# A chunk's first accumulator leaves PSUM through VectorE in place of ScalarE

**Profile.** The page is one execution under the profiler, slowest core; times in us unless marked ns, Lnnn a source line. Parts: engine busy times, 40 slices in busy tenths (PEclk is TensorE's granted clock), DMA queues, the critical chain, the costliest instruction groups (busy, mean ns, idle before and its releaser), DMA issues.

```text
span 528.1 us, 6718 instructions
## 1 busy us (share of the span) xinstructions
PE 476.9 (90%) x2562; PEld 417.0 (79%) x2562; DVE 365.5 (69%) x421; ACT 245.1 (46%) x333; POOL 258.3 (49%) x212
## 2 busy tenths in 40 slices
PE   2969326959999999999989999999999999999996
PEld 2969315838888888888878888888888887888985
DVE  4041428885986977887677797877787779657651
ACT  4040413573456544745454456554644474535330
POOL 6777770887887878687607770787100000000000
PEclk9999999989999999999999999999999999999998
DMA  8941035545543463454434444444333243324100
GB/s 319 372 162 7 6 78 158 134 109 134 148 134 92 121 162 79 131 139 108 111 103 116 121 120 124 121 119 122 107 116 116 83 148 116 97 86 126 38 2 0
DMA packets 36004, 61.86 MB, mean 117 GB/s; under 512 B 7162, under 2 KB 10874, under 8 KB 35716
## 3 DMA queue, kind: packets, MB, share of 16 engines
q1 hardware_dynamic: 29316, 59.61, 35.1%
q0 software_dynamic: 6656, 1.82, 6.0%
HBM read 56.29 MB, written 5.12 MB: 116 GB/s over the span
## 4 chain that ended last, share of the span: by engine, by line
PE 85%; DVE 4%; DMA 4%; ACT 3%; issue 2%; SPq 1%; DVEq 0%; ACTq 0%
PE psA L380 9%; PE psA L381 9%; PE psB L383 9%; PE psB L384 9%; PE psB L385 9%; PE psA L382 9%; PE psO L404 7%; PE psO L407 7%; PE psO L406 6%; PE psX L360 3%; PE psO L329 2%; DMA R<-XD 2%; PE psO L330 2%; DMA XD<-X 1%; DMA w2raw<-in_w2c 1%
## 5 line engine op out<-in xcount | busy, mean ns | idle before, releaser
L316 POOL DMA_INDIRECT E<-in_table,idx x208 | 258.1, 1241 | 112.8 <-issue 77.1
L654 DVE TENSOR_TENSOR Qb<-R,S 117x1024 f32<-117x1024 f32 x96 | 117.1, 1220 | 36.8 <-PE psB L385 21.4
L505 ACT CAST QHb<-Qb 117x1024 fp32r<-117x1024 f32 x96 | 100.9, 1051 | 75.9 <-DVE Qb L654 75.6
L660 DVE TENSOR_TENSOR QLb<-Qb,QHb 117x1024 fp32r<-117x1024 f32 x96 | 116.7, 1225 | 15.2 <-ACT QHb L505 14.9
L380 PE MATMUL psA<-QHb,AH 117*128 117x512 f32 x192 | 77.0, 401 | 10.7 <-DVE QLb L660 10.7
L381 PE MATMUL psA<-QLb,AH 117*128 117x512 f32 x192 | 75.7, 394 | 0.0
L383 PE MATMUL psB<-QHb,BH 117*128 117x512 f32 x192 | 75.6, 394 | 0.0
L384 PE MATMUL psB<-QLb,BH 117*128 117x512 f32 x192 | 75.4, 393 | 0.0
L385 PE MATMUL psB<-QHb,BL 117*128 117x512 f32 x192 | 75.3, 392 | 0.0
L382 PE MATMUL psA<-QHb,AL 117*128 117x512 f32 x192 | 75.3, 392 | 0.0
L511 ACT ACTIVATE A<-psO,shift,scale 128x256 f32<-128x256 f32 x56 | 31.4, 563 | 51.5 <-PE psO L407 51.1
(11 more groups left out here) (129 smaller groups left out, 847.9 us busy)
## 6 DMA issues: line engine op xcount, KB each, us to landing
R<-XD SPq DMA_DIRECT2D x96, 234.0 KB
S<-XD SPq DMA_DIRECT2D x64, 234.0 KB
XD<-X SPq DMA_DIRECT2D x32, 156.0 KB
R<-XD SPq DMA_DIRECT2D x64, 78.0 KB
E<-in_table,idx POOLq DMA_INDIRECT x208
w2raw<-in_w2c SPq DMA_DIRECT2D x3, 832.0 KB, 6.7
w1raw<-in_w1c SPq DMA_DIRECT2D x3, 832.0 KB, 11.4
d1raw<-in_W SPq DMA_DIRECT2D x1, 2048.0 KB, 19.7
```

The lines of the kernel that those rows point to most:

```text
L316: pool.indirect_dma_start(E[p][:, f, :], None, table, bass.IndirectOffsetOnAxis(ap=idx[:, t, f:f + 1], axis=0), element_offset=f * V * SW) ...
L505: copy(grouped(c, g, QHb, QHs)[:, :, :], grouped(c, g, Qb, Qs)[:, :, :]).then_inc(qh_done, 1)
L654: tt(grouped(c, g, Qb, Qs)[:, :, :], R[u][:, :].rearrange("p (a x) -> p a x", a=1).broadcast_to([KR, w, CW]), S[c % 2][:, 0:w, :], ALU.mul ...
L660: tt(grouped(c, g, QLb, QLs)[:, :, :], grouped(c, g, Qb, Qs)[:, :, :], grouped(c, g, QHb, QHs)[:, :, :].bitcast(fp32), ALU.subtract).then_ ...
```

**Old kernel.**

| what | value |
| --- | --- |
| time, median of 3 runs | 530.28 us (528.62 to 530.97) |
| profiled execution: time | 529.87 us |
| profiled execution: span | 528.1 us |
| TensorE busy | 476.9 us, 90% of the span |
| VectorE busy | 365.5 us, 69% |
| ScalarE busy | 245.1 us, 46% |
| GpSimd busy | 258.3 us, 49% |
| chain that ended last | PE 85%, DVE 4%, DMA 4%, ACT 3%, issue 2%, SP queue 1% |

**Computes.**

```python
x_embeds = emb_W[fld, discrete_x]                                  # 1024 x 26 x 16
h = concat([x_embeds.reshape(B, -1), dense_x]);  # three layers: relu(bn(h @ W + b)), 1024, 512, 256 wide
x0 = concat([x_embeds, dense_x[:, :, None] * dense_proj], axis=1)  # 1024 x 39 x 16
xj = x0
for W in (cin_W0, cin_W1, cin_W2):
    cin_out = einsum('bcd,bnd,fcn->bfd', xj, x0, W)
    p_list.append(cin_out.sum(axis=-1))
    xj = cin_out
cin_logits = concat(p_list, axis=1) @ cin_out_W + cin_out_b
return linear_logits + dnn_logits + cin_logits
```

**Patch.** VectorE takes over the wait for a chunk's last matmul group and the copy of psA to x1. It performs them at the head of chunk_sum, and ScalarE goes on directly to the rounding of the next group.

```diff
--- before.py
+++ after.py
@@ -541,12 +541,6 @@
                         for layer, m0, mt in PIECES:
                             if kind == "out" and which[1:] == [layer, m0 + mt - 1]:
                                 high_activations(which[0], layer, m0, mt)
-                act.wait_ge(grp_done, 4 * n + 4)
-                if n and (n - 1) % NG:
-                    act.wait_ge(acc_done, 3 * ((n - 1) // NG) + (n - 1) % NG)
-                elif n:
-                    act.wait_ge(xy_done, n)
-                copy(x1[:, :], psA[n % 2][:, :]).then_inc(x1_done, 1)
                 if n + 2 < NC:
                     round_high(n + 2, n + 2, 0)
 
@@ -662,6 +656,12 @@
 
             def chunk_sum(n):
                 c, g = n % NCH, n % NG
+                dve.wait_ge(grp_done, 4 * n + 4)
+                if n and (n - 1) % NG:
+                    dve.wait_ge(acc_done, 3 * ((n - 1) // NG) + (n - 1) % NG)
+                elif n:
+                    dve.wait_ge(xy_done, n)
+                copy(x1[:, :], psA[c % 2][:, :]).then_inc(x1_done, 1)
                 dve.wait_ge(x1_done, n + 1)
                 stt(acc[:, :] if g == 0 else x1[:, :], psB[c % 2][:, :], prm[:, CO:CO + 1], x1[:, :],
                     ALU.add, ALU.mult).then_inc(xy_done, 1)
```

**Effect.** Change in run time: +0.67%.

The kernel after the change took 534.6 us, the median of 5 runs (532.93 to 535.22), against 530.97 us before in the same session. The ratio is 1.0067, with a 95% interval of 1.0034 to 1.0099, so it is slower by about 3.6 us. The profiled execution took 535.22 us, with a span of 533.4 us.

A forecast was written before the change was run, and what follows sets the result against it. The prediction took TensorE to bound the kernel. Its terms, 0.65 + 1.3 + 0.4 - 1.15 + 0.1 = +1.3 us on 530.3, were shaded slightly down to 531.2 us, with a range of 529.0 to 533.4 us.

The forecast's parts named there:

- What bounds the kernel: TensorE bounds it from about 88 to 522 us; its only notable waits there are for EX, 8.7 us in two.
- The other tile boundaries: Margins of nearly nothing to 1 us, and similar waits that hide most of a copy: together +0.4 us.
- First boundary: The sum at 111.15 us starts without a wait, in the chain to the 6.4 us wait: TensorE resumes 0.65 us later.
- Second boundary: At 163 us, EX has 0.2 us margin; a 0.45 us wait hides part of 3 x 0.65 us, some 1.3 us remains.
- Fourth boundary: At 263.36 us ScalarE copies late; with VectorE copying, its next step starts about 1.15 us sooner, shortening the 2.3 us wait.
- The copy and the end: A VectorE copy of 512 columns takes 0.65 us; at the end one copy replaces the other, +0.1 us.
- The deduction for ScalarE: The forecast was shaded slightly below its sum of +1.3 us on 530.3 because freed ScalarE rounds sooner.
- one way to a slower kernel: Nothing hides the copies, the late one yields no gain, four boundaries slip by 0.65 to 1.8 us each: about 534 us.

**Why the prediction was wrong.**

**The main cause.** The kernel became slower because VectorE's copy, 0.684 us in the median, stands in VectorE's fixed order ahead of results that TensorE waits for at a few places. Giving VectorE an extra copy while ScalarE kept its own made the kernel slower by about 5.3 us (536.99 against 531.68 us); leaving the copy out on both engines made it faster than before by about 3.8 us (527.89 us). Three copies alone, those at the ends of chunks 23, 24 and 25, cost 1.9 us by the medians and 2.4 us by the ratio, of the 3.6 us; 27 others together cost nothing that can be measured (ratio 1.001, 0.9988 to 1.0032), as a loss and a gain among them cancel. The two copies left, in chunks 0 and 1, were not moved alone.

**What bounds the kernel: half right, and here the prediction failed.** It said that the change counts only where it moves EX, the embeddings that ScalarE spreads once a tile for TensorE to transpose, and at the very end. There was another wait that it passed over: the dense network's first layer (L404) stops for the low part of its input, which VectorE forms behind the sum of chunk 25. The page before shows that wait as 1.3 us before L404, with "issue" in place of a releaser. After the change it was 2.09 us against 1.25, and TensorE was 0.85 us later by it. The same layer, which serves two tiles at a time, cost 0.23 us for the preceding pair at 333.5 us, where the kernel before did not stop. The label hid VectorE; the program's semaphores show it.

**The other tile boundaries: mis-sized.** The prediction gave the boundaries other than the first, second and fourth +0.4 us together, as a wait of VectorE would hide most of a copy at each. The trace shows 0.23 us at the third and 0.71 us at that of tile 7, 0.9 us in all. At tile 7 such a wait, 0.45 us, does hide most of the copy just ahead. But VectorE works without a gap from the copy of the chunk before that, so 0.69 us and about 0.24 us arrive together, and EX, ready at 432.97 us before for a matmul at 433.18, had 0.2 us to spare. With the two waits of the first layer, the term is 2.0 us in place of 0.4.

**The clock: not foreseen.** Behind the longer wait the granted clock was 0.50 (1.2 GHz) for 3.4 us, which made TensorE 1.5 us later in that execution. The stretch at half clock behind the wait at 117 us also cost 1.0 us more than before. How much of the median this explains stays open: with three copies moved, an equally long wait of 2.12 us was followed by full clock. Runs with like mean clocks differ by about 2.6 us: before, 14 runs at 0.986 have a median of 532.1 us, and after, the three runs at 0.985 to 0.987 have one of 534.8 us. This speaks for the waits carrying most of the 3.6 us and the clock some of the rest; it does not show it, as the two groups come from different sessions and a mean does not tell where the clock was low.

**First boundary: right.** Predicted was that TensorE resumes 0.65 us later, as the sum ahead of EX starts without a wait. EX came 1.79 us later, of which 1.07 us was a transfer that came later in that execution, and 0.7 us the copy. Other runs bear this out: from the start of that chunk's last product to the matmul that waits for EX it took 7.39 to 7.42 us in the four executions in which VectorE made no copy there, and 7.98 and 8.11 us in the two in which it did.

**Second boundary: the mechanism was right, but it was hidden in the profiled execution.** Predicted was 1.3 us from three copies that the waits of VectorE hide only in part, and 0.11 us appeared, since TensorE was itself already 2.8 us late there. With copies on VectorE in all chunks but five it was 1.15 us, and with the extra copy in all chunks 1.04 us.

**Fourth boundary: right.** Predicted was -1.15 us from a sum that no longer waits for ScalarE's late copy, measured -1.04 us. The wait for EX went from 2.25 to 1.17 us.

**The copy and the end: right.** 0.65 us was estimated for the copy and 0.684 us measured; +0.1 us was expected at the end and +0.15 us measured.

**The deduction for ScalarE: not borne out.** The forecast was 0.4 us below its own sum because the freed ScalarE would round sooner. But ScalarE's idle time before the rounding of Qb, spent waiting for VectorE's products, rose from 75.6 to 89.9 us.

Worked out from the trace, the sum of the waits is 0.7 + 0.11 + 0.23 - 1.04 + 0.23 + 0.71 + 0.85 + 0.15 = 1.9 us, and 3.0 us with the 1.15 us at the second boundary that other runs show. The prediction had 1.3 us. The upper end of its range, 533.4 us, lay 3.1 us above the 530.3 us that it started from; these waits would just have fitted, and nothing was left for the clock or for a kernel before that took 530.97 us in the same session.

The prediction named one way to a slower kernel, to about 534 us: nothing hides the copies, the late copy at the fourth boundary gives no gain, and four boundaries slip. The measured 534.6 us lies close to it by luck, for that gain came (-1.04 us), and two of the larger losses, before the first layer and by the clock, were not in it.

The Trainium skill, "Perfetto Trace Analysis", section "Optimizing Scalar/DVE Operations", says that where ScalarE or VectorE is not saturated but causes bubbles on other engines, breaking up instructions may let work be done sooner. The case occurs here: VectorE was busy for 72% of the span and still held TensorE up. No run here breaks up an instruction.

**What to carry to other kernels.**

Before work is moved to an engine with idle time, list every wait of the bounding engine, including those that the profile shows as "issue", and find the semaphore in the program; then follow the receiving engine back from that point to its last idle time, and count all the moved instructions in between. Idle time elsewhere does not help an instruction that stands ahead of such a point. The move can be made chunk by chunk: 27 copies moved here cost nothing in sum, because one place lost 1.15 us and another gained 1.08 us, so the chunks ahead of the first are better left where they were. That choice was not run.

**What the runs showed of the hardware.**

The same wait of TensorE, 2.09 us with all copies moved and 2.12 us with three, was followed by 3.4 us at a granted clock of 0.50 in one execution and by full clock in the other. At the fourth boundary a wait of 2.25 us was followed by full clock before the change, and one of 2.84 us, with the extra copy on VectorE, by a stretch at 0.50. Run times of one kernel go with the mean clock: with three copies moved, runs at a mean granted clock of 0.992 or more took 531.0 to 532.1 us, and those at 0.987 or 0.988 took 533.2 to 534.9. The mean alone does not set the order, though: the kernel before has six runs at 0.979 or 0.980 that took only 529.15 to 530.23 us.
